# Three blocks of a graph network made one

**Profile.** One profiled execution on the slowest core, in us unless ns is written; L12 is line 12 of the kernel. 1 busy time (PEld: TensorE's weight loads), 2 busy tenths in 40 slices (PEclk: granted clock), 3 DMA queues, 4 the chain that ended last, 5 costly groups with the idle time before them and its releaser, 6 DMA issues. The chain is left out here.

```text
span 1044.9 us, 15795 instructions
## 1 busy us (share of the span) xinstructions
PE 981.1 (94%) x5652; PEld 795.2 (76%) x5652; DVE 601.5 (58%) x1272; ACT 312.8 (30%) x892; POOL 61.9 (6%) x114
## 2 busy tenths in 40 slices
PE   7999998999999999986699985999999999999997
PEld 4777676999999999984466653666997557878785
DVE  8887897999999999996222225552111112332331
ACT  2444344366565566422011111221111112210100
POOL 2000000000000000111122210000000000000000
PEclk9999998999999999989799996999999999999999
DMA  6000011011111111017572237115100005000002
GB/s 157 2 1 1 6 50 26 25 38 37 36 48 48 49 36 36 14 45 256 169 254 91 91 151 207 45 44 190 46 1 1 1 1 143 5 30 29 22 9 61
DMA packets 39570, 65.29 MB, mean 62 GB/s; under 512 B 21010, under 2 KB 24862, under 8 KB 39384
## 3 DMA queue, kind: packets, MB, share of 16 engines
q1 hardware_dynamic: 36873, 54.13, 16.7%
q0 software_dynamic: 2080, 10.23, 3.0%
q10 hardware_dynamic: 559, 0.16, 0.1%
HBM read 47.74 MB, written 16.76 MB: 62 GB/s over the span
## 5 line engine op out<-in xcount | busy, mean ns | idle before, releaser
L989 PE MATMUL O<-X,masks 125*125 125x264 f32 x1200 | 282.1, 335 | 2.9 <-DVE masks L1209 2.9
L986 PE MATMUL O<-X,CSR 125*125 125x132 f32 x1080 | 246.6, 228 | 0.0
L989 PEld LDWEIGHTS O<-X,masks 125*125 125x125 f32 x1200 | 224.0, 189 | 3.1 <-issue 3.1
L1209 DVE SCALAR_TENSOR_TENSOR masks<-a2b,NA,CSR 125x375 fp32r<-125x375 f32 (+1 forms) x360 | 212.3, 645 | 9.4 <-PE O L989 6.7
L986 PEld LDWEIGHTS O<-X,CSR 125*125 125x125 f32 x1080 | 207.5, 192 | 0.0
L1929 DVE SCALAR_TENSOR_TENSOR UL<-pw,dinv,UH 125x768 fp32r<-125x768 f32 x20 | 20.4, 1018 | 110.1 <-ACT UH L1852 110.1
L1709 PE MATMUL pw<-W 128*125 128x384 f32 x240 | 80.7, 494 | 1.0 <-ACT W L1845 1.0
L432 PE MATMUL pc<-ohs_a,ohd 125*125 125x512 f16 x375 | 77.8, 346 | 1.7 <-DVE ohs_a L637 1.6
L1709 PE MATMUL pw<-region,xr_or_h 128*125 128x384 f32 x240 | 77.6, 486 | 0.0
L1709 PEld LDWEIGHTS pw<-region,xr_or_h 128*125 128x125 f32 x240 | 45.1, 188 | 32.1
L1709 PEld LDWEIGHTS pw<-W 128*125 128x125 f32 x240 | 45.0, 191 | 31.8 <-issue 2.8
(11 more groups left out here) (244 smaller groups left out, 1403.6 us busy)
## 6 DMA issues: line engine op xcount, KB each, us to landing
a2b<-a_rows SPq DMA_DIRECT2D x12, 610.4 KB
W<-in_L_ffn_W SPq DMA_DIRECT2D x4, 1152.0 KB, 6.5
WM<-in_L_ffn_W SPq DMA_DIRECT2D x4, 1152.0 KB, 9.3
xr_or_h<-in_x SPq DMA_DIRECT2D x10, 336.0 KB
XH<-in_x SPq DMA_DIRECT2D x12, 280.0 KB
z_rows<-region SPq DMA_DIRECT2D x10, 336.0 KB
region<-y_rows SPq DMA_DIRECT2D x10, 336.0 KB
x_rows<-xr_or_h SPq DMA_DIRECT2D x10, 336.0 KB
```

Of the source, the lines that this page charges most:

```text
L986: nc.tensor.matmul(O[0:P, bank, d - d0, 2 * DP:4 * DP], CSR[:, s, d * P:(d + 1) * P], X[:, buf, s, 4:6, :].rearrange("p k d -> p (k d)"), ...
L989: ins = nc.tensor.matmul(O[0:P, bank, d - d0, 0:4 * DP], kept, X[:, buf, s, 0:4, :].rearrange("p k d -> p (k d)"), start=s == 0, stop=s == ...
L1209: nc.vector.scalar_tensor_tensor(masks[:, s, 0:(d1 - d0) * P], a2b[:, buf, d0 * P:d1 * P], NA1[:, s, bass.ds(h, 1)], CSR[:, s, d0 * P:d1 * ...
```

**Timings so far.**

- median of 3 runs: 1049.97 us (1049.43 to 1051.14)
- the profiled execution's own time: 1046.74 us
- its span: 1044.9 us
- PE busy: 981.1 us (94%)
- DVE busy: 601.5 us (58%)
- ACT busy: 312.8 us (30%)
- POOL busy: 61.9 us (6%)
- granted TensorE clock, mean: 0.975

**Computes.**

```python
x = x + L0_gnn(layernorm(x), src, dst, W, attn_l, attn_r, W_res)     # attention over edges, 12 heads

z = layernorm(x)                                                     # L0_ffn
top = argmax(z @ Wg + bg, axis=-1)
h = gelu(einsum('te,neh->nth', z, W1) + b1[:, None, :])              # 4 experts, hidden size 384
y = einsum('nth,nhe->nte', h, W2) + b2[:, None, :]
x = x + einsum('nte,tn->te', y, one_hot(top, 4))

z = layernorm(x)                                                     # L1_gnn
h = relu(gcn_conv(z, W1, b1, src, dst))
x = x + gcn_conv(h, W2, b2, src, dst)

x = x + L1_ffn(layernorm(x))                                         # 768 -> 384 -> 768 with mixed coefficients
```

**Change tried.** The blocks at lines 1456 and 1653 are gone; the body of each of their engines stands behind that engine's body in the block at line 846. All tiles and semaphores of the three stages are made ahead of that block, at the same places in memory. Semaphores and tiles that shared a name get one each (`s_h4`, `HT4`, `pt4`, `ZT_late`, `pt_late`). Four waits are new or have moved to another engine, and the reload of `x2` reports for each tile instead of for each pair. The bodies are otherwise the same, instruction for instruction.

```diff
+        s_b1c = sem("moe_b1_copied")
...
         with nc.Block() as block:
...
@@ sync
                 sp.dma_start(be2[:, :, :], a["L0_ffn_b2"].partition_broadcast(128)).then_inc(s_b4, 16)
+
+                for j in range(SLOTS):
+                    sp.wait_ge(s_xs[j], 16)
...
+                for u in range(2):
+                    sp.wait_ge(s_ys[u], 16 * len(range(u, NS, 2)))
+                y_t = y_rows[1:N + 1, :].rearrange("(t p) f -> p t f", p=P)
+                for t in range(NT):
+                    for lo, hi in SHARES:
+                        sp.dma_start(YG[lo:hi, t, :], y_t[lo:hi, t, :]).then_inc(s_rows[t], 16)
@@ gpsimd
                 answer_inverse_sqrt(pool, gdeg[:, :])
+
+                pool.wait_ge(s_zst, 16 * (2 * NT + 1))
+                pool.wait_ge(s_map, 1)
+                gather(0)
...
-                    for u in range(2):
-                        pool.wait_ge(s_ys[u], 16 * len(range(u, NS, 2)))
@@ tensor, between the experts and the graph convolution
+                pe.wait_ge(s_hs, NS)
+                pe.wait_ge(s_xtc, 2 * NS)
+                pe.wait_ge(s_yc, NS)
                 nc.tensor.transpose(pa[0:NT, 0, 0:P], dinv[:, :], ident[0:P, 0:P]).then_inc(s_drt, 1)
@@ scalar
-                nc.scalar.copy(b1T[:, :, :].rearrange("p e m -> p (e m)"), pb1[:, 0:NEXP * MH])
+                nc.scalar.copy(b1T[:, :, :].rearrange("p e m -> p (e m)"), pb1[:, 0:NEXP * MH]).then_inc(s_b1c, 1)
+                act.wait_ge(s_b1c, 1)
@@ sync and vector, the last layer
-                            sp.dma_start(XR[lo:hi, t, :], x2_t[lo:hi, t, :]).then_inc(s_back[t // 2], 16)
+                        sp.dma_start(XR[lo:hi, t, :], x2_t[lo:hi, t, :]).then_inc(s_rows[t], 16)
-                        dve.wait_ge(s_back[t // 2], 64)
+                    dve.wait_ge(s_rows[t], 96)
```

More of the change, by code:

```diff
@@ new lines, in _ @@
+                sp.dma_start(PN, a["L1_ffn_w_proj"].rearrange("(k p) h -> p k h", p=128)).then_inc(s_raw, 16)
+                sp.wait_ge(s_xst, 32 * NT)
+                sp.wait_ge(s_w, 2 * NT)
+                for t in range(NT):
+                    for lo, hi in SHARES:
+                        sp.dma_start(XR[lo:hi, t, :], x2_t[lo:hi, t, :]).then_inc(s_rows[t], 16)
+                for t in range(NT):
+                    sp.wait_ge(s_yd7, 2 * t + 2)
+                    for lo, hi in SHARES:
+                        sp.dma_start(out_t[lo:hi, t, :], Y7[lo:hi, t % 2, :]).then_inc(s_st7[t % 2], 16)
@@ L909, in _ @@
+                for j in range(2):
+                    sp.wait_ge(s_st7[j], 32 * NB)
             @block.gpsimd
@@ L928, in _, with scatter @@
                 answer_inverse_sqrt(pool, gdeg[:, :])
+                def scatter(j):
+                    pool.wait_ge(s_yc, j + 1)
+                    nc.gpsimd.indirect_dma_start(
+                        out=y_rows, out_offset=bass.IndirectOffsetOnAxis(ap=slot_out[:, j:j + 1], axis=0),
+                        in_=YS[:, j % 2, :], in_offset=None).then_inc(s_ys[j % 2], 16)
+                pool.wait_ge(s_zst, 16 * (2 * NT + 1))
+                pool.wait_ge(s_map, 1)
+                gather(0)
+                pool.wait_ge(s_xs[0], 16)
+                for j in range(1, SLOTS):
+                    gather(j)
+                for j in range(NS):
+                    if j + SLOTS < NS:
+                        pool.wait_ge(s_xt, j + 1)
+                        gather(j + SLOTS)
+                    scatter(j)
+                for n in range(2 * NT):
+                    answer_inverse_sqrt(pool, rstd[:, n % NT:n % NT + 1])
             @block.tensor
@@ L1065, in _, with turn_slots @@
                 ins.then_inc(s_tabd, 1)
+                def turn_slots(j):
+                    pe.wait_ge(s_xs[j % SLOTS], 16 * (j // SLOTS) + 16)
+                    if j:
+                        pe.wait_ge(s_xtc, 2 * j)
+                    for k in range(KF):
+                        ins = nc.tensor.transpose(pt4[:, k // 4, (k % 4) * ST:(k % 4 + 1) * ST],
+                                                  XS[:, j % SLOTS, k * 128:(k + 1) * 128], ident[:, :])
+                    ins.then_inc(s_xt, 1)
@@ new lines, in first_layer @@
+                def first_layer(j):
+                    pe.wait_ge(s_xtc, 2 * j + 2)
+                    if j >= 2:
+                        pe.wait_ge(s_hs, j - 1)
+                    pe.wait_ge(s_wm, experts[j] * 32 + 32)
+                    for k in range(KF):
+                        ins = nc.tensor.matmul(ph[:, j % 2, 0:HID], XT[:, j % 2, k, :], WM1[:, experts[j], k, :],
+                                               start=(k == 0), stop=(k == KF - 1))
+                    ins.then_inc(s_h4, 1)
@@ new lines, in turn_hidden, with second_layer @@
+                def turn_hidden(j):
+                    pe.wait_ge(s_hs, j + 1)
+                    if j:
+                        pe.wait_ge(s_hg, MH * j)
+                    for m in range(MH):
+                        ins = nc.tensor.transpose(pht[:, m * ST:(m + 1) * ST], HS[:, j % 2, m * 128:(m + 1) * 128],
+                                                  ident[:, :])
+                    ins.then_inc(s_ht, 1)
+                def second_layer(j):
+                    pe.wait_ge(s_hg, MH * j + MH)
+                    if j:
+                        pe.wait_ge(s_yc, j)
+                    for g in range(2):
+                        for m in range(MH):
+                            ins = nc.tensor.matmul(py[:, g, 0:HALF], HT4[:, j % 2, m, :],
+                                                   WM2[:, experts[j], m, g * HALF:(g + 1) * HALF],
+                                                   start=(m == 0), stop=(m == MH - 1))
+                    ins.then_inc(s_y, 1)
@@ new lines, in _ @@
+                pe.wait_ge(s_eid, 1)
+                experts = [expert_of(pe, j) for j in range(2)]
+                turn_slots(0)
+                first_layer(0)
+                turn_slots(1)
+                for j in range(NS):
+                    turn_hidden(j)
+                    if j + 1 < NS:
+                        first_layer(j + 1)
+                    if j + 2 < NS:
+                        experts.append(expert_of(pe, j + 2))
+                    if j + 2 < NS:
+                        turn_slots(j + 2)
+                    second_layer(j)
@@ new lines, in turn_z, with weigh @@
+                def turn_z(t):
+                    pe.wait_ge(s_z, t + 1)
+                    if t:
+                        pe.wait_ge(s_ztc, 2 * t)
+                    for k in range(KF):
+                        ins = nc.tensor.transpose(pt_late[:, k // 4, (k % 4) * P:(k % 4 + 1) * P],
+                                                  Z[:, t % 2, k * 128:(k + 1) * 128], ident[0:P, 0:P])
+                    ins.then_inc(s_zt, 1)
+                def weigh(n, x_of, w, between=None):
+                    for g in range(2):
+                        if g and between:
+                            between()
+                        for f in range(KF):
+                            ins = nc.tensor.matmul(pw[0:P, n % 2, g, 0:HALF], x_of(f, g), w[:, f, g * HALF:(g + 1) * HALF],
+                                                   start=(f == 0), stop=(f == KF - 1))
+                    ins.then_inc(s_w, 1)
@@ new lines, in aggregate_turned @@
+                def aggregate_turned(exact):
+                    for f in range(KF):
+                        for n, (lo, hi) in enumerate(THREE):
+                            i = len(THREE) * f + n
+                            if i >= 2:
+                                pe.wait_ge(s_h, i - 1)
+                            for s in range(NT):
+                                if i == 0:
+                                    pe.wait_ge(s_ul, s + 1)
+                                for part, u in enumerate((UH, UL)):
+                                    x = u[:, s, f * 128:(f + 1) * 128]
+                                    ins = nc.tensor.matmul(pa[:, i % 2, 0:hi - lo], x if exact else x.bitcast(F32),
+                                                           (CSR if exact else CS)[:, s, lo:hi],
+                                                           start=(s == 0 and part == 0), stop=(s == NT - 1 and part == 1))
+                            ins.then_inc(s_a, 1)
@@ new lines, in weigh_again, with hidden, of @@
+                def weigh_again():
+                    def hidden(t):
+                        n = [x for x, (lo, hi) in enumerate(THREE) if t * P + P - 1 < hi][0]
+                        def of(f, g):
+                            if g == 0:
+                                pe.wait_ge(s_hr, len(THREE) * f + n + 1)
+                            return H1T[:, f, t * P:(t + 1) * P]
+                        return of
+                    pe.wait_ge(s_gw2, 16)
+                    for t in range(NT):
+                        if t >= 2:
+                            pe.wait_ge(s_ul, NT + t - 1)
+                        weigh(t, hidden(t), GW2)
```

(192 more changed lines are left out.)

647 lines of the change are left out of this document (153 added, 494 removed).

**Forecast.** PE was taken to bound the stages between the joints, standing idle at the joints themselves. The terms 1.3 + 2.3 = 3.6 us took 1049.97 to 1046.4 us, with a range of 1045.0 to 1048.2 us.

**Effect.** New time over old: 0.9962, so close to no change.

| | before | after |
|---|---|---|
| median of 10 runs, in turn on one chip | 1048.76 us (1046.29 to 1051.14) | 1045.28 us (1042.08 to 1047.00) |
| ratio after / before | | 0.9962, 95% interval 0.9947 to 0.9976 |
| the profiled execution's own time | 1046.74 us | 1042.08 us |
| its span | 1044.9 us | 1040.3 us |

The kernel is 0.38% faster: 4.0 us, with 2.5 to 5.6 us as the interval (each from the ratio times 1048.76 us).

A forecast was written before the change was run, and what follows sets the result against it.

The forecast's parts named there:

- first joint: Engines' meeting ahead of the expert stage: the gather should start 1.3 us earlier, 1.63 us less 0.3 us for one signal.
- second joint: Engines' meeting behind the expert stage, from last scatter to reload of `y_rows`: 2.3 us gained.
- The place of the change: Only idle time at the two meetings of the expert stage shrinks; all later work should move forward.
- the waits for each tile of the reload of `x2`: In a stage that PE bounds: forecast to cost zero.
- The added waits: On PE and ACT, for work finished before PE's inputs arrive: forecast to cost nothing.
- The clock: Behind both meetings of the expert stage: if it rises at the same distance from the resumed work, the sum holds.
- the slower rival: Full clock returns 9 us later over both joints: 4.5 us lost against 3.6 gained, 1050.9 us; chance of slower 0.04.

**Where the prediction failed, and what held.**

**The cause of the gain.** Two places at which all engines met are gone, and each gave its time to everything behind it. With the first joint (ahead of the experts) put back alone the kernel is still 0.34% faster than before (ratio 0.9966), with the second (behind the experts) put back alone only 0.10% (0.9990, interval up to 1.0000). The second joint is the larger part, and most of it is one instruction. At the end of a block GpSimd drains itself. In the kernel before, that drain stands behind its wait for the last scatter and takes 2.19 of the 2.97 us in which no DMA runs. A meeting of the engines with that drain added starts the reload 2.14 us later than the same meeting without it (5.29 against 3.15 us behind the last scatter's start). Of the remaining cost of a block's end, an empty block shows 0.36 us, and the meeting under 0.1 us.

**The step that failed: the first joint.** The forecast took the 1.63 us from the end of the cast that writes the slot table to the first gather, left 0.3 us for one signal, and counted the other 1.3 us as gain. It gave 0.73 us. Without the joint the gather still starts 0.84 to 0.90 us behind the end of the cast, in each of the six kernels that lack the joint. GpSimd waits for the cast by an instruction of its own, and the gather starts 0.84 us after that wait has ended, before the change as well as after it (498.56 to 499.40 and 496.42 to 497.26 us). The 0.3 us were right only for a DMA that carries its wait itself: a scatter starts 0.28 us behind the addition that it waits for (621.73 + 0.96 to 622.97). It is not that the gather is the first of its kind: with an indirect DMA ahead of it, it started 0.76 us after its wait. What GpSimd does in the 0.84 us is not shown.

**The second joint.** The forecast read the scatter's packets as ending at about 629.0 us, had 2.7 us of silence from there, left 0.4 us for the signal from the landed scatter to SyncE, and counted 2.3 us. The signal was right: from the last packet to the reload it is 0.41 us in the kernel after (625.65 to 626.06). The silence was mis-sized: the last packet is at 628.75 us, not 629.0, which one microsecond's mean could not show, and the silence is 2.97 us. The difference, 2.56 us, is what the joint gave in the profiled pair, and it was 2.65 us between the kernels with that joint alone and with the other alone (5.73 against 3.08 us from scatter to reload). In this pair a quarter of a microsecond went back at once: the first reload reached its addition 3.77 us behind its issue, against 3.52 us. That is not the change: in the eight traces this time lies between 3.2 and 4.4 us, and with the first joint alone put back it was 3.19 us.

**The place of the change.** The forecast was that only the idle time at the two joints shrinks and that the work behind moves forward as a whole, since TensorE bounds it. That held. In the profiled pair the joints gave 0.73 and 2.56 us and the first weighing matmul was 5.40 us earlier; from 646 us to the end the lead of the matmuls stays between 4.67 and 4.72 us. So the waits for each tile of the reload of `x2`, forecast at nothing, cost nothing.

**The added waits** were forecast at nothing and cost nothing that the trace shows. Three stand ahead of TensorE's transposition of `dinv`, which starts at 622.84 us, 11 us ahead of the first transposes that matter. One is on ScalarE, ahead of its first GELU. A fifth, SyncE's for the scatters, moved there from GpSimd.

**The clock.** The forecast let the granted clock rise at the same distance from the resumed work. It did not. From the first transposes to the level 1.00 it took 8.2 us before and 6.5 us after in the expert stage, 5.6 us before and 7.0 us after in the convolution. In these two traces the clock fell and rose 4.0 us earlier at both places (rises at 511.7 and 507.7 us, 644.9 and 640.9 us), while the work came 2.24 us earlier at the first and 5.41 us earlier at the second. The two errors nearly cancelled (0.87 us won, 0.8 us lost). That is luck, and the slower rival, in which the clock returns 9 us late, was not far-fetched in kind: the second stage had 1.4 us of it.

**The sum.** 3.6 us were forecast, 1.3 for the first joint and 2.3 for the second. The profiled pair gives 3.29 us for both joints, 3.04 us with its slower first reload; the ten runs give 4.0 us with an interval of 2.5 to 5.6 us, and the same block with one idle indirect DMA added gives 0.9976 (0.9963 to 0.9988), 2.5 us. These agree within their intervals. That the total came near is in part luck: 0.6 us too much at the first joint stood against 0.3 us too little at the second. The forecast time of 1046.4 us lies 1.1 us above the measured 1045.28 us, and as much lies in its starting point: the kernel before was taken at 1049.97 us and ran at 1048.76 us in the ten runs.

**What is not the change.** Of the 4.6 us by which the two profiled spans differ, 1.41 us were won before either joint was reached. They come from the clock where attention begins: in 180 to 190 us its mean is 0.80 before and 1.00 after, and from 180.3 to 183.7 us the lead of the matmuls grows from -0.2 to 1.4 us, with the same instructions. The moment at which the slot table is written lay between 496.2 and 498.8 us in eight kernels, and the layout of the blocks does not sort these numbers. The two early ones, the kernel after and the meeting without a drain, have means of 1.00 and 0.97 in 180 to 190 us, the six others 0.75 to 0.90. A meeting by semaphore has the table at 496.41 us, the same meeting with a drain further on at 498.81 us, and the drain cannot touch that point. Why the clock differs there is not shown.

**What to carry to other kernels.**

- A block's end is cheap where GpSimd has drained long before and dear where GpSimd arrives last, with a first drain behind its indirect DMAs: look at which engine is last. If the joint has to stay, a meeting by one semaphore cost under 0.1 us where the block's end cost 2.6 us. Such a meeting has no drain in it; this kernel has four new waits instead.
- Take the price of a signal from the same kind of wait, with the same kind of instruction behind it. A DMA that carried its wait itself started 0.27 us behind the signal; the gather behind a wait of its own started 0.84 us after that wait.
- An interval that both kernels will have is no gain. The 0.84 us between the wait and the gather stood in the trace of the kernel before.
- Read the end of a transfer from short windows (0.25 us and less here) when a term of the sum is 0.4 us: the mean of one microsecond placed it 0.25 us late.
- For a gain of 0.3%, read the joints in the traces, step by step, and let the runs only confirm. A single pair of spans here mixes 3.0 us of change with 1.6 us of clock.

**What the runs showed of the hardware.**

- GpSimd's first drain behind its indirect DMAs took 2.18 to 2.19 us at the second joint, though the last scatter had landed by then; put off to the end of the program, where its last elementwise instruction runs, it took 2.80 us, against 0.65 us where a drain had gone before. A drain right behind another took 0.03 us, and a whole empty block 0.36 us. The Trainium skill, "VectorE: DVE Perf Modes", section "The DRAIN you can't avoid", gives about 12 ns for the drains of a kernel's preamble and postamble, on all five engines; the 2.19 us here are a drain inside the kernel, behind GpSimd's indirect DMAs.
- Five engines met over one semaphore in under 0.1 us, no more than two traces differ by.
- SyncE's reload started 0.41 us behind the last packet of the scatter (625.65 to 626.06 us).
- The distance from the first work to the granted clock of 1.00 differed between executions, 5.6 to 8.2 us, for stages whose first instructions are the same. Where the clock rose 1.7 us earlier against the work, the first expert layer took 0.9 us less; where it rose 1.4 us later, the weighing took 0.7 us more.
